# First expert layer in pairs with five weight buffers, and unit-matrix products in TensorE's waits in small layers

## What was changed

A new helper issues products of a float16 128x128 unit matrix with itself, repeated four times (512 columns), into a PSUM bank that nothing reads. It is called with 9 products at the entry of every layer but the four cross-attentions, and with 40, 56, 9, 58, 60, 22 and 50 at seven waits inside small layers. l0f is rewritten: no loops; experts in the order 0, 2, 1, 3, 4, 6, 5, 7; `down` for two experts at a time, each with 32 weight columns and an output of 32 PSUM partitions, the two interleaved product by product; five weight buffers; three `up` ahead of the first `down`, over three PSUM banks instead of two; and an `own` of 2048 columns instead of 8320 to clear.

```diff
@@ -194,7 +194,15 @@
                 last = nc.tensor.transpose(dst[:, i * 128:i * 128 + 128], src[:, i * 128:i * 128 + 128], ident)
             return last
 
+        def keep_busy(bank, n):
+
+            for _ in range(n):
+                nc.tensor.matmul(ps[:, bank, :].rearrange("p (a b) -> p a b", a=4), ident16[:, :],
+                                 bc(ident16[:, :], 1, 4), start=True, stop=True)
+
         def enter_pe(S):
+            if S.layer not in ("l0x", "l2x", "l3x", "l1x"):
+                keep_busy(7, 9)
             S.eng.wait_ge(*S.at("dve", "xn"))
             transposes(ps[:, 0, :], xn[:, :], 2).then_inc(*S.sig("xnT"))
             S.eng.wait_ge(*S.at("dve", "xnT"))
@@ -1077,6 +1085,7 @@
             for i, name in enumerate(("wq", "wk", "wv")):
                 last = mm(ps[:, 1 + i, 0:256], [(xnT[:, c, :], Wk(l, name, 2)[:, c, :]) for c in range(2)])
             last.then_inc(*S.sig("qkv"))
+            keep_busy(7, 40)
             S.eng.wait_ge(*S.at("dve", "rot"))
             transposes(ps[:, 0, :], rot, 4).then_inc(*S.sig("qkT"))
             S.eng.wait_ge(*S.at("dve", "Qh"))
@@ -1084,6 +1093,7 @@
                 last = mm(psf[:, h * 128:h * 128 + 128],
                           [(Qh[:, h * 128:h * 128 + 128], qkT[:, 256 + (h // 8) * 128:384 + (h // 8) * 128])])
             last.then_inc(*S.sig("scores"))
+            keep_busy(7, 56)
             S.eng.wait_ge(*S.at("dve", "At"))
             transposes(psf[:, 2048:], At, 8).then_inc(*S.sig("AtT"))
             S.eng.wait_ge(*S.at("dve", "AtT"))
@@ -1146,99 +1156,95 @@
             norm_pool(S, 8, "headln")
 
 
-        AHEAD = 4
-        w1b, w2b = area(8704, AHEAD, 4096)[:, :, 0:2048], area(8704, AHEAD, 4096)[:, :, 2048:4096]
         hT = area(0, 2, 128)
-
-
-        BLOCK = 8 * 128
-        own = area(256, E0 * (BLOCK + T // E0))
-        EXPERT_SLOT = (1, 2, 0, 3)
-        expert_in = [sem(f"expert_loaded{i}") for i in range(AHEAD)]
+        own = area(256, E0 * 8 * 32).rearrange("p (s f t) -> p s f t", s=E0, f=8)
+        EXPERT_AT = (12800, 16896, 8704, 20992, 2560)
+        EXPERT_BUFFER = (0, 1, 2, 3, 4, 0, 1, 2)
+        EXPERT_ORDER = (0, 2, 1, 3, 4, 6, 5, 7)
+        expert_in = [sem(f"expert_loaded{i}") for i in range(len(EXPERT_AT))]
         up_done, biased_done, gelu_done, down_done = (sem("expert_up"), sem("expert_biased"), sem("expert_gelu"),
-                                                      sem("expert_down"))
+                                                      sem("expert_pair_down"))
         TE = T // E0
 
+        def expert_weights(s):
+
+            at = EXPERT_AT[EXPERT_BUFFER[s]]
+            return area(at, 2, 1024), area(at + 2048, 8, 256)
+
+        def expert_arrived(s):
+
+            return expert_in[EXPERT_BUFFER[s]], 32 * (1 + EXPERT_BUFFER[:s].count(EXPERT_BUFFER[s]))
+
         def l0f_sp():
-            def load(e, u, first):
-                if not first:
-                    sp.wait_ge(down_done, e - (AHEAD - 1))
-                b = EXPERT_SLOT[u]
-                sp.dma_start(w1b[:, b, :].rearrange("p (c f) -> p c f", c=2),
-                             d["l0f_w1"][bass.ds(e, 1), :, :].rearrange("o (c p) f -> p (o c) f", p=128)
-                             ).then_inc(expert_in[u], 16)
-                sp.dma_start(w2b[:, b, :].rearrange("p (k n) -> p k n", k=8),
-                             d["l0f_w2"][bass.ds(e, 1), :, :].rearrange("o (k p) n -> p (o k) n", p=128)
-                             ).then_inc(expert_in[u], 16)
+            def load(s):
+                e, u = EXPERT_ORDER[s], EXPERT_BUFFER[s]
+                w1, w2 = expert_weights(s)
+                if u in EXPERT_BUFFER[:s]:
+                    sp.wait_ge(down_done, EXPERT_BUFFER.index(u) // 2 + 1)
+                sp.dma_start(w1, d["l0f_w1"][e, :, :].rearrange("(c p) f -> p c f", p=128)).then_inc(expert_in[u], 16)
+                sp.dma_start(w2, d["l0f_w2"][e, :, :].rearrange("(k p) n -> p k n", p=128)).then_inc(expert_in[u], 16)
             SPS.layer = "l0a"
             sp.wait_ge(*SPS.at("dve", "xn"))
-            for u in range(2):
-                load(u, u, True)
+            for s in range(2):
+                load(s)
             SPS.layer = "l0f"
             sp.wait_ge(*SPS.at("dve", "xn"))
-            for u in range(2, AHEAD):
-                load(u, u, True)
-            with sp.Fori(1, E0 // AHEAD) as i:
-                for u in range(AHEAD):
-                    load(i * AHEAD + u, u, False)
+            for s in range(2, E0):
+                load(s)
 
         def l0f_pe(S):
-            def up(e, u):
-                pe.wait_ge(expert_in[u], (e - u) * (32 // AHEAD) + 32)
-                w1 = w1b[:, EXPERT_SLOT[u], :].rearrange("p (c f) -> p c f", c=2)
+            def up(s):
+                e = EXPERT_ORDER[s]
+                pe.wait_ge(*expert_arrived(s))
+                if s > 2:
+                    pe.wait_ge(biased_done, s - 2)
+                w1 = expert_weights(s)[0]
                 for f in range(8):
-                    last = mm(ps[:, u % 2, f * TE:f * TE + TE],
-                              [(w1[:, c, f * 128:f * 128 + 128], xnT[:, c, bass.ds(e * TE, TE)]) for c in range(2)])
+                    last = mm(ps[:, s % 3, f * TE:f * TE + TE],
+                              [(w1[:, c, f * 128:f * 128 + 128], xnT[:, c, e * TE:e * TE + TE]) for c in range(2)])
                 last.then_inc(up_done, 1)
 
-            def down(e, u):
-                pe.wait_ge(gelu_done, e + 1)
-                w2 = w2b[:, EXPERT_SLOT[u], :].rearrange("p (k n) -> p k n", k=8)
+            def down(pair):
+
+                pe.wait_ge(gelu_done, 2 * pair + 2)
                 for f in range(8):
-                    last = nc.tensor.matmul(ps[:, 4, 0:256], own[:, bass.ds(e * BLOCK + f * 128, 128)], w2[:, f, :],
-                                            start=False, stop=False, skip_group_check=True)
+                    for s in (2 * pair, 2 * pair + 1):
+                        c = 32 * (EXPERT_ORDER[s] // 2)
+                        last = nc.tensor.matmul(ps[c:c + 32, 4, 0:256], own[:, s, f, :], expert_weights(s)[1][:, f, :],
+                                                start=False, stop=False, skip_group_check=True)
                 last.then_inc(down_done, 1)
             nc.tensor.matmul(ps[:, 4, 0:256], zeros[:, 0:128], zeros[:, 0:256], start=True, stop=False,
                              skip_group_check=True)
-
-            up(0, 0)
-            with pe.Fori(0, E0 // AHEAD - 1) as i:
-                for u in range(AHEAD):
-                    up(i * AHEAD + (u + 1), (u + 1) % AHEAD)
-                    down(i * AHEAD + u, u)
-            for e in range(E0 - AHEAD, E0):
-                if e + 1 < E0:
-                    up(e + 1, (e + 1) % AHEAD)
-                down(e, e % AHEAD)
+            up(0)
+            up(1)
+            up(2)
+            for pair in range(E0 // 2):
+                down(pair)
+                for s in (2 * pair + 3, 2 * pair + 4):
+                    if s < E0:
+                        up(s)
 
         def l0f_dve(S):
             S.eng.wait_ge(loaded["l0f"], 16)
-
-            def expert(e, u):
-                dve.wait_ge(up_done, e + 1)
-                if not isinstance(e, int):
-                    dve.wait_ge(gelu_done, e - 1)
-                nc.vector.tensor_tensor(heads(hT[:, u, :], 8), heads(ps[:, u, 0:128], 8),
-                                        bc(W("l0f", "b1")[:, bass.ds(e * 8, 8)], 2, TE), ALU.add
+            S.link(nc.vector.memset(own, 0.0), "own")
+            for s in range(E0):
+                e = EXPERT_ORDER[s]
+                dve.wait_ge(up_done, s + 1)
+                if s > 1:
+                    dve.wait_ge(gelu_done, s - 1)
+                nc.vector.tensor_tensor(heads(hT[:, s % 2, :], 8), heads(ps[:, s % 3, 0:128], 8),
+                                        bc(W("l0f", "b1")[:, e * 8:e * 8 + 8], 2, TE), ALU.add
                                         ).then_inc(biased_done, 1)
-            S.link(nc.vector.memset(own, 0.0), "own")
-            expert(0, 0)
-            expert(1, 1)
-            with dve.Fori(1, E0 // 2) as i:
-                expert(i * 2, 0)
-                expert(i * 2 + 1, 1)
-            dve.wait_ge(down_done, E0)
+            dve.wait_ge(down_done, E0 // 2)
             leave_dve(S, ps[:, 4, 0:256], W("l0f", "b2"))
 
         def l0f_act(S):
-            def expert(e, u):
-                act.wait_ge(biased_done, e + 1)
-                mine = heads(own[:, bass.ds(e * (BLOCK + TE), BLOCK)], 8)[:, :, 0:TE]
-                nc.scalar.activation(mine, heads(hT[:, u, :], 8), ACT.Gelu_apprx_tanh).then_inc(gelu_done, 1)
             S.eng.wait_ge(*S.at("dve", "own"))
-            with act.Fori(0, E0 // 2) as i:
-                expert(i * 2, 0)
-                expert(i * 2 + 1, 1)
+            for s in range(E0):
+                o = TE * (EXPERT_ORDER[s] % 2)
```

(7 more changed lines are left out.)

## The program it belongs to

```python
x = x + _L0_attn_ref(_layernorm(x, axis=-1), ...)
x = x + _L0_ffn_ref(_layernorm(x, axis=-1), L0_ffn_w1, L0_ffn_b1, L0_ffn_w2, L0_ffn_b2)
...
# in _L0_ffn_ref; tokens: 8 experts x 16 tokens x 256
    h = jnp.einsum('etd,edf->etf', tokens, w1) + b1[:, None, :]      # f = 1024
    h = jax.nn.gelu(h)
    y = jnp.einsum('etf,efd->etd', h, w2) + b2[:, None, :]
```

## The kernel as it stood

| | |
|---|---|
| median of 3 runs | 3181.8 us (3177.67 to 3186.47) |
| profiled execution: time, span | 3173.45 us, 3171.7 us |
| TensorE matmuls busy | 2455.7 us (77%) |
| VectorE busy | 1674.6 us (53%) |
| ScalarE busy | 1626.3 us (51%) |
| chain that ended last | PE 58%, DVE 26%, issue 8%, ACT 4% |
| mean granted TensorE clock | 0.889 |
| l0f: first product to last | 591.6 to 659.4 us of the span |

### Profiler output for the unedited kernel

How to read it: one execution, slowest core, us unless ns; L and a number is a source line. 1 busy time by engine, 2 the same in 40 slices (tenths; PEclk the granted TensorE clock), 3 DMA queues, 4 the chain that set the end, 5 groups by cost and what they waited for, 6 DMA issues and landing times.

```text
span 3171.7 us, 56781 instructions
## 1 busy us (share of the span) xinstructions
PE 2455.7 (77%) x21348; PEld 1530.6 (48%) x21348; DVE 1674.6 (53%) x2176; ACT 1626.3 (51%) x1983; POOL 496.7 (16%) x346
## 2 busy tenths in 40 slices
PE   5887996657888502776999999999973777799547
PEld 2333554533366301222777776777762333455326
DVE  6997674368734465887222222222226899200374
ACT  4886893034644000554666665666620777799000
POOL 1320000000000052000333333333300222000000
PEclk8998997679999655998999999999985999899778
DMA  4557883351000243221222222222202454775232
GB/s 161 178 175 179 208 203 88 133 200 47 0 1 0 92 139 101 64 64 49 68 71 71 71 60 79 71 71 71 71 9 106 154 169 139 156 150 126 91 106 81
DMA packets 161851, 322.97 MB, mean 102 GB/s; under 512 B 15936, under 2 KB 101568, under 8 KB 160464
## 3 DMA queue, kind: packets, MB, share of 16 engines
q1 hardware_dynamic: 156624, 304.70, 33.7%
q0 software_dynamic: 5120, 16.78, 1.9%
HBM read 268.30 MB, written 53.12 MB: 101 GB/s over the span
## 4 chain that ended last, share of the span: by engine, by line
PE 58%; DVE 26%; issue 8%; ACT 4%; POOL 2%; DMA 1%; DVEq 1%; ACTq 0%; POOLq 0%; SPq 0%
PE ps L205 26%; PE ps L898 12%; PE ps L523 5%; PE ps L514 5%; DVE big L578 4%; DVE newmax L983 3%; DVE big L588 3%; PE ps L859 2%; PE ps L1498 2%; POOL big L1931 2%; PE ps L194 1%; ACT big L431 1%; PE ps L1198 1%; PE ps L863 1%; PE ps L2172 1%
## 5 line engine op out<-in xcount | busy, mean ns | idle before, releaser
L205 PE MATMUL ps<-big 128*128 128x512 f16 (+6 forms) x3820 | 793.2, 351 | 69.3 <-POOL big L696 49.7
L205 PEld LDWEIGHTS ps<-big 128*128 128x128 f16 (+3 forms) x3820 | 372.1, 109 | 389.9 <-issue 122.2
L1012 DVE TENSOR_TENSOR big<-big 128x1024 f16<-128x1024 f32 x196 | 240.2, 1225 | 587.8 <-ACT big L815 587.8
L898 PE MATMUL ps<-big 128*128 128x193 f16 x4704 | 424.4, 246 | 0.0
L431 ACT ACTIVATE big<-ps 128x1024 f32<-128x1024 f32 x392 | 400.7, 1024 | 42.8 <-PE ps L514 15.8
L898 PEld LDWEIGHTS ps<-big 128*128 128x128 f16 x4704 | 398.1, 97 | 46.8 <-DVE big L1012 0.5
L1036 POOL TENSOR_TENSOR big<-big 128x578 f16<-128x578 f32 x196 | 289.9, 1480 | 789.1 <-ACT big L821 789.1
L814 ACT ACTIVATE big<-ps 128x1024 f16<-128x1024 f32 x196 | 200.8, 1024 | 308.0 <-PE ps L205 308.0
L578 DVE TENSOR_REDUCE big<-ps 128x896 f32 (+1 forms) x224 | 243.3, 1086 | 15.6 <-PE ps L477 11.2
L523 PE MATMUL ps<-big 128*17 128x128 f32 x6272 | 247.1, 275 | 5.1 <-DVE big L640 1.4
L514 PE MATMUL ps<-big 98*128 98x256 f16 x1568 | 238.5, 275 | 2.7 <-ACT big L431 2.7
(11 more groups left out here) (415 smaller groups left out, 2781.4 us busy)
## 6 DMA issues: line engine op xcount, KB each, us to landing
big<-in_ctx_tiles SPq DMA_DIRECT2D x196, 289.0 KB, 2.8
big<-keys_split SPq DMA_DIRECT2D x336, 112.0 KB
values<-big SPq DMA_DIRECT2D x28, 952.0 KB, 6.8
big<-values SPq DMA_DIRECT2D x56, 476.0 KB
keys_split<-big SPq DMA_DIRECT2D x56, 448.0 KB, 3.5
big<-in_ctxT SPq DMA_DIRECT2D x42, 448.0 KB, 6.8
big<-in_ctxR SPq DMA_DIRECT2D x42, 448.0 KB, 5.9
big<-in_l0f_w SPq DMA_DIRECT2D x16, 1024.0 KB, 7.6
```

What stands on the lines that cost most here:

```text
L205: last = nc.tensor.matmul(out, a, b, start=(i == 0), stop=(i == len(pairs) - 1))
L898: last = nc.tensor.matmul(ps[:, 4 + j // 2, j % 2 * 193:j % 2 * 193 + 193], part[:, u, j * 128:j * 128 + 128], src[:, 384:577], start=Fals ...
L1012: nc.vector.tensor_tensor(Pl[:, u, :], P[:, u, :], Ph[:, u, :], ALU.subtract).then_inc(lo_done, 1)
```

## Timing with the edit

The edit hardly moved the run time (-0.42%).

The kernel took 3166.8 us after the change (median of 6 runs, 3162.4 to 3170.1) and 3179.9 us before it (median of 6, 3171.5 to 3186.5): 13.0 us less, a ratio of 0.9958 with a 95% interval of 0.9943 to 0.9973.

A forecast was written before the change was run, and what follows sets the result against it. TensorE was taken to bound the expert layer and, on the path of the other small layers, to work mostly at half clock. Expert layer minus 2 and unit products minus 16 gave 3181.8 - 18 = 3164 us, range 3148 to 3179.

The forecast's parts named there:

- Overlapping downs save up to half: Expert layer l0f: products into different column groups overlap, a pair's down takes 3.6 us for 7.1; four pairs, minus 14.
- Ups in a row lose the clock: Expert layer l0f: 16-column ups, now three and two in a row, run four to five of eight at half, 42 us.
- The expert layer's net, minus 2 us: Expert layer l0f: ups 42 us, downs 22, waiting for gelu 2; 66 us for 67.8, minus 2.
- waiting for the gelu: Expert layer l0f: 2 us of waiting for gelu within the 66 us forecast.
- The unit products' minus 16 us: l0a, l1a, l1f, l2a, l2f, l3a, l3f: 27 us to be had, clock lost at some 40%, leaving minus 16.
- 56 products, eight of them at half, fill 13.8. So they mostly fit: l0a, wait of 15.8 us between scores and transposes: the block fills 13.8; the 8 transposes after can halve, 1.98 to 1.
- a loss in 40% of the places: Seven small layers: the clock will have fallen again, or not yet risen, at some 40% of the 27 us.
- The way to a slower kernel: Half clock throughout: l0a wait overrun 8 us, three more 5 to 9, expert layer 14 longer; about 3225 us; chance 0.05.

## Looking back

### Why the direction and the size came out as they did

The kernel got faster by 13 us (3179.9 to 3166.8 us, a ratio of 0.9958, interval 0.9943 to 0.9973). The forecast was 18 us less, 3164 us: 2 from the expert layer and 16 from the unit products. That the sum came close is in part luck: the first term was too small and the second more than twice too large.

The main cause is that two independent parts each shorten TensorE's stretches of the path. The rewritten expert layer alone took the kernel to a ratio of 0.9982 (interval 0.9967 to 0.9997), the unit products alone to 0.9977 (0.9963 to 0.9992); together 0.9958. In the expert layer the downs fell from 32.2 to 22.5 us and the ups rose from 34.4 to 40.0, which is the 4.1 us that the layer lost. Of the unit products it is the short blocks of nine, at the layers' entries and in l1f, that count: with the six long blocks taken out of the changed kernel the ratio was 0.9954 (0.9940 to 0.9967). Rows account for some 4 us of what they bring (the entry transposes 0.45 us for 0.70, eight times, and l1f's query products 7.43 for 9.76); where the rest lies is open.

**Overlapping downs save up to half: right.** The forecast was 3.6 us for a pair's down, where two single ones took 7.1. At a clock of 1.00, seen where unit products kept it up, a pair took 3.58 us, 1.98 times as fast. In the changed kernel itself the four took 22.5 us (5.0 to 6.3 each), because each began at half clock; the forecast was 22. The Trainium skill, in "TensorE: Matmul & The Clock Gate", Part 3, gives 2.38 times for three column tiles; by the trace, two tiles come close to the full factor of two, and the four column groups of l0x were already the sign of it (16 records of 128 columns in 0.56 us).

**Ups in a row lose the clock: right, in mechanism and in size.** An up's products have 16 columns. The forecast was 42 us for the eight, four to five of them at half clock; they took 40.0, at 27.8 if all had been at full. With two unit products after every eight records, in the fourth to eighth up, the clock stayed at 1.00, those ups took 5.05 us each with the added work, and the layer went from 69.2 to 66.5 us. The weight transfers were not what slowed the ups: they ran at full speed beside 394 GB/s. The Trainium skill, in "TensorE: Matmul & The Clock Gate", Part 1, puts the clock down to how busy TensorE has been. Here it was busy for all of 15 us of ups at a mean clock of 0.55, so the engine's busy time in a profile does not tell whether it will hold its clock.

**The expert layer's net, minus 2 us: a little low.** The layer went from 73.4 us to 69.2 in the changed kernel, to 70.7 without unit products, and to 70.9 and 70.8 in two kernels with the same expert layer and the same blocks of nine. So 2.5 to 4.1 us is what it gained, and the unit products have no steady part in it. The 2 us that the forecast gave to waiting for the gelu were 0.7. By its ratio the new expert layer alone brought some 6 us, of which its own layer shows 2.7.

**The unit products' minus 16 us: the step that failed.** The forecast took 27 us of half-clock work behind the waits and gave 60% of it to the change. Measured were about 7 us (0.9977 of 3178). The step went wrong in "56 products, eight of them at half, fill 13.8. So they mostly fit". The block in l0a ran at full clock throughout, 12.1 us at 0.216 us each, and left 3.7 us of the wait idle; the 58 of l2a left 3.9, the 50 of l3f 2.8. In that idle time the clock fell again, and the transposes and products behind it ran as before or nearly so (3.69 and 7.0 us in l2a). Lengthening three blocks to 66, 70 and 58 products, so that 1.6, 1.3 and 1.0 us were left, brought 1.7, 3.2 and 3.6 us in the three layers, and a ratio of 0.9942 (0.9928 to 0.9956; this overlaps the change's, but l2a and l3f were steady within 0.5 us in the seven other kernels). Such a gap behind the block, which the forecast counted as a loss in 40% of the places, cost the gain in nearly all of l0a, l2a and l3f.

**The way to a slower kernel**, the clock at half throughout and blocks that overrun their waits, did not appear: the long blocks ran at full clock and ended early, not late. The nearest to an overrun was a block of nine at half clock in l1f, 4.02 us on the chain of the kernel with the unit products alone, and it ended as its wait did.

**Chance.** The same unchanged cross-attention l0x took 522.4 to 526.7 us in eight profiles, and l3a 48.3 and 48.4 us in two and 52.2 to 53.4 in the other six, whether its block of 60 was there or not. So the 5.1 us that l3a gave in the first pair of profiles cannot be credited to its block. The moment at which the clock falls moves with everything ahead of it, so a layer's gain has to be seen in more than one profile.

### What to carry to other kernels

A product fed in only to hold the clock must stand close to the work that it is for: size the block by its full-clock duration, against the wait as measured with the block in, since idle rests of 2.8 to 3.9 us undid it here. Narrow products in a row can lose the clock even where TensorE is never idle (a mean of 0.55 over 15 us of ups here), so interleave them with wide ones rather than batch them. If there is no useful wide work, useless wide work can pay: it did here behind a stretch of wide products alone, and did not at the start of the layer. When two changes are joined, time each alone: here the dearest part, six blocks with 286 products, brought nothing.

### What the runs showed of the hardware that was not expected

- A mixture that holds the full clock does not raise it. Unit products among the narrow ones left the clock at 0.50 for 24 us at the start of the expert layer, and held it at 1.00 for 36 us after one down of wide products alone. It does not hold it everywhere either: at the very start of the layer the clock was 1.00, and the same mixture lost it with its second pair of unit products.
- Float32 weight loads of 32 columns took 106 to 110 ns at least, where those of 128 columns took 190.
- Unit products in the wait ahead of a narrow stretch can move a fall of the clock to a worse place: the old expert layer with them began with 1.8 us less in its first two ups (11.7 for 13.5) and lost it again, 9.5 us for its last two downs instead of 8.7.
